# Split fp32r products and plain fp32 products in a two-layer cross-attention kernel

### What does this kernel compute?

```python
x = x + _L0_xattn_ref(_layernorm(x), ctx, ...)   # 32 heads of 32, 8 KV heads, softmax(q k / sqrt(32)) v, then wo
x = x + _L0_ffn_ref(_layernorm(x), ...)          # W_base, plus top 2 of 8 rank-16 experts
x = x + _L1_xattn_ref(_layernorm(x), ctx, ...)   # 32 heads of 128, 4 KV heads, keys = context + latents (1536)
x = x + _L1_ffn_ref(_layernorm(x), ...)          # top 16 of 64 rank-8 experts, no base matrix
```

### Which lines change?

All split products become one plain fp32 matmul each; the splits and their buffers go. Layer 0's packed scores keep their three fp32r parts. The weight ring gets four slots instead of two, the query weights two instead of one; the context stays in the on-chip memory between its uses instead of being loaded and split again, and keys and values no longer pass through device memory. In layer 1's attention, scores use four single banks (one maximum and one exponential for each 128 x 512), turned probabilities use two banks and are copied out by ScalarE (one in three) and VectorE (two in three), and the value product of a block comes two blocks after its transposes. Loops over batches and KV heads are unrolled.

```diff
-            def mm3(o, wh, wl, mh, ml, start, stop, check=True):
-                pe.matmul(o, wh, mh, start=start, stop=False, skip_group_check=not check)
-                pe.matmul(o, wh, ml, start=False, stop=False, skip_group_check=not check)
-                return pe.matmul(o, wl, mh, start=False, stop=stop, skip_group_check=not check)
...
-                            for o, wh, wl, mh, ml, opens, check in chunks[c][1](c, s, k):
-                                mm = mm3(o, wh, wl, mh, ml, first and opens, last, check)
+                            for o, stationary, moving, opens, check in bank(c, slot(w0 + c), k):
+                                mm = pe.matmul(o, stationary, moving, start=first and opens, stop=last, skip_group_check=not check)
...
-                        if u < UT - 1:
-                            pe.matmul(o, vw[:, g % 2, c, 0:VW], ph0[:, n % RP0, m], start=c == 0, stop=False)
-                            mm = pe.matmul(o, vw[:, g % 2, c, 0:VW], pl0[:, n % RP0, m], start=False, stop=False)
-                        else:
-                            mm = pe.matmul(o, vx[:, g % 2, i, 0:VW], ex[:, j % 2, m], start=False, stop=c == C0 - 1)
+                        mm = pe.matmul(ps[0:VW, OB0[j % 2], :], v0[:, c, q, :], e0[:, n % RE0, i * T:(i + 1) * T], start=c == 0, stop=c == C0 - 1)
...
+LEAD1, LAG1, SR1, RT1 = 4, 2, 4, 4
+TB1, PVB, QB = (4, 5), 6, 7
...
+                    def scores1(j, c):
+                        n = j * C1 + c
+                        t, k = c // 3, c % 3
...
+                        if n >= SR1:
+                            pe.wait_ge(e_done, chunk1(b, h, j, c) - SR1 + 1)
...
+                        pe.matmul(ps[:, n % SR1, :], q1[:, j % 2, t * P:(t + 1) * P], k1[:, h, k * 512:(k + 1) * 512],
+                                  start=True, stop=True).then_inc(s_ready, 1)
...
+                    for c in range(C1):
+                        scores1(0, c)
+                        if c < DC:
+                            q_project(1, [c])
+                    for c in range(4):
+                        scores1(1, c)
+                        q_project(2, [c])
...
+                        for c in range(C1):
+                            turn1(j, c)
+                            ahead = ahead1(j, c)
+                            if ahead is not None:
+                                scores1(*ahead)
+                            if c < 4 and j + 2 < R1:
+                                q_project(j + 2, [c + 4])
+                            if c >= 8 and j + 3 < R1:
+                                q_project(j + 3, [c - 8])
+                            pending.append((j, c))
+                            while len(pending) > LAG1 or pending[0][0] < j:
+                                pv1(*pending.pop(0))
+                            if c == 6:
+                                spread_inverses(j)
```

More of the change, by code:

```diff
@@ L183, in block_program @@
-        with ExitStack() as part:
+            cx = sb("cx", [P, DC, S], F32, part)
+            k0h = sb("k0h", [P, 2, S], F32R, part)
+            k0l = sb("k0l", [P, 2, S], F32R, part)
+        e1 = sb("e1", [P, 2 * TT, S1], F32)
+        with ExitStack() as part:
+            kp = sb("kp", [P, 3, S], F32R, part)
+            qp = sb("qp", [P, 2, R0, T], F32R, part)
+            qh = sb("qh", [P, KV0, T], F32R, part)
+            ql = sb("ql", [P, KV0, T], F32R, part)
+            v0 = sb("v0", [P, C0, KV0, VW], F32, part)
+            nmh = sb("nmh", [R0, T], F32R, part)
+            nml = sb("nml", [R0, T], F32R, part)
+            rb0 = sb("rb0", [P, T], F32, part)
+            low0 = sb("low0", [P, 2, T], F32, part)
@@ L184, in block_program @@
+        with ExitStack() as part:
+            k1 = sb("k1", [P, KV1, S1], F32, part)
+            v1 = sb("v1", [P, C1, KV1 * HD1], F32, part)
+            with ExitStack() as inner:
+                eT = sb("eT", [P, RT1, T], F32, inner)
+                q1 = sb("q1", [P, 2, T], F32, inner)
+                rb1 = sb("rb1", [P, T], F32, inner)
+                qw = sb("qw", [P, NQR, DC, P], F32, inner)
             bias_sb = sb("bias_sb", [P, D], F32, part)
@@ L446, in store @@
-                def store(i, acc, dst_h, dst_l):
-                    wait(acc_evac, b * NACC + (acc + 2))
-                    high, low = stage(i)
-                    sp.dma_start(dst_h, high.bitcast(F32)).then_inc(st_done[STAGE[i]], 16)
-                    sp.dma_start(dst_l, low.bitcast(F32)).then_inc(st_done[STAGE[i]], 16)
-                def wait_stores(first, last):
-                    for slot in sorted(set(STAGE[first:last])):
-                        wait(*stored(b, max(i for i in range(first, last) if STAGE[i] == slot)))
@@ new lines, in batch @@
+                    load_ctx(c)
+                    if c == 3:
+                        if b > 0:
+                            for t in range(TT):
+                                wait(ev_dve, (b - 1) * NED + D_ORDER.index(("bw", 2 * t + 1)) + 1)
+                                sp.dma_start(out[b - 1, t * P:(t + 1) * P], x[:, t, :]).then_inc(out_stored, 16)
+                            wait(out_stored, b * TT * 16)
+                        sp.dma_start(x[:, :, :], x_in[b].rearrange("(t p) d -> p t d", p=P)).then_inc(x_landed, 16)
@@ new lines, in pack_max, with store_sum @@
+                def pack_max(q):
+                    wait(mx0_done, item0(b, q, 2 * GT) + (2 if q + 1 < KV0 else 1))
+                    for r, row in ((0, nmh), (1, nml)):
+                        sp.dma_start(qp[NK0 + r:NK0 + r + 1, q % 2, :, :].bitcast(F32), row[:, :].bitcast(F32)).then_inc(m_packed[q % 2], 16)
+                def store_sum(q, j):
+                    wait(sum0_out, head0(b, q, j) + 1)
+                    sp.dma_start(sum0s[b:b + 1, q, j * T:(j + 1) * T], low0[HD0:VW, j % 2, :]).then_inc(sum0_stored[j % 2], 16)
@@ new lines, in load_sums, with store_inverses, load_inverses @@
+                def load_sums(q):
+                    wait(sum0_stored[0], sum0_count(b, q, 2))
+                    wait(sum0_stored[1], sum0_count(b, q, 3))
+                    sp.dma_start(sum0[:, :], sum0s[b, q].rearrange("(p n) -> p n", p=P)).then_inc(sum0_landed, 16)
+                def store_inverses(q):
+                    wait(inv0_done, b * KV0 + q + 1)
+                    sp.dma_start(inv0s[b, q].rearrange("(p n) -> p n", p=P), inv0[:, :]).then_inc(inv0_stored, 16)
+                def load_inverses(q):
+                    wait(inv0_stored, (b * KV0 + q + 1) * 16)
+                    if b * KV0 + q > 0:
+                        wait(act0_done, b * KV0 + q)
+                    for j in range(R0):
+                        sp.dma_start(rb0[j * HD0:(j + 1) * HD0, :],
+                                     inv0s[b:b + 1, q, j * T:(j + 1) * T].to_broadcast([HD0, T])).then_inc(rb0_landed, 16)
@@ L531, in _ @@
+                for q in range(4, KV0):
+                    load_g(G_Q0 + q, wq0_tile(q))
                 load_g(G_WO0, rows(wo0, 0))
+                load_g(G_WO0 + 1, rows(wo0, 1))
                 pack_max(0)
-                load_g(G_WO0 + 1, rows(wo0, 1))
-                wait(acc_evac, b * NACC + (A_Q0 + 9))
-                def next_q(g, j):
-                    if g + 2 < KV0:
-                        wait(st_ready, tile0(b, g, j, UT - 1) + 1)
-                        pack_q(g + 2, j)
@@ L542, in _ @@
[L542 to L568 removed]
+                load_g(G_WO0 + 2, rows(wo0, 2))
@@ new lines, in batch, with next_q @@
+                wait(ev_dve, b * NED + D_ORDER.index(("q0", 7)) + 1)
+                load_g(G_WO0 + 3, rows(wo0, 3))
+                def next_q(q, j):
+                    if q + 2 < KV0:
+                        wait(st_ready, tile0(b, q, j, UT - 1) + 1)
+                        pack_q(q + 2, j)
+                for q in range(KV0):
+                    if q > 0:
+                        next_q(q - 1, 3)
+                    if 0 < q and q + 2 < KV0:
+                        wait(st_ready, tile0(b, q, 0, 0))
+                        pack_k(q + 2)
+                    if q > 0:
+                        store_sum(q - 1, 2)
+                    next_q(q, 0)
+                    if q > 0:
+                        store_sum(q - 1, 3)
+                        load_sums(q - 1)
+                    next_q(q, 1)
+                    if q > 0:
+                        store_inverses(q - 1)
+                        load_inverses(q - 1)
+                    store_sum(q, 0)
+                    if q + 1 < KV0:
+                        pack_max(q + 1)
+                    next_q(q, 2)
+                    store_sum(q, 1)
@@ L653, in _, with load_wo1 @@
-                with sp.Fori(0, KV1 - 1) as h:
-                    head_weights(h, True)
-                head_weights(KV1 - 1, False)
+                for c in range(DC):
+                    load_g(G_KV1 + c, rows(w_kv1, c))
+                wait(ev_dve, b * NED + D_ORDER.index(("base", 7)) + 1)
+                load_q(0, 0)
```

(190 more changed lines are left out.)

1264 lines of the change are left out of this document (375 added, 889 removed).

### What did one profiled run look like?

One profiled execution on the slowest core, in us unless ns is written; L12 is line 12 of the kernel. 1 busy time (PEld: TensorE's weight loads), 2 busy tenths in 40 slices (PEclk: granted clock), 3 DMA queues, 4 the chain that ended last, 5 costly groups with the idle time before them and its releaser, 6 DMA issues.

```text
span 3782.0 us, 50720 instructions
## 1 busy us (share of the span) xinstructions
PE 3584.5 (95%) x16896; PEld 2804.7 (74%) x16896; DVE 1948.3 (52%) x2504; ACT 1767.7 (47%) x2487; POOL 1179.2 (31%) x591
## 2 busy tenths in 40 slices
PE   8999999899999999999889999998999999999998
PEld 7666678787787787787676656786877877877876
DVE  5666212455455455455556663124554554554555
ACT  3678522454354454454236785224543544544542
POOL 5688743111111111111256887431111111111112
PEclk9999999999999999999999999999999999999999
DMA  5111334202002002000251113342021020021002
GB/s 176 42 43 29 101 115 137 78 29 68 29 29 67 29 29 67 29 29 28 74 176 44 41 29 101 115 137 78 29 68 29 29 67 29 29 67 29 29 28 73
DMA packets 187100, 231.86 MB, mean 61 GB/s; under 512 B 19728, under 2 KB 128272, under 8 KB 186832
## 3 DMA queue, kind: packets, MB, share of 16 engines
q1 hardware_dynamic: 186832, 228.36, 19.2%
HBM read 181.64 MB, written 33.82 MB: 57 GB/s over the span
## 4 chain that ended last, share of the span: by engine, by line
issue 71%; POOL 27%; PE 1%; POOLq 0%; DVE 0%; ACT 0%; DVEq 0%
POOL pl L1308 10%; POOL gl L1308 9%; POOL qwl L1308 4%; POOL cl L1308 2%; POOL act L1369 0%; PE ps L672 0%; PE ps L673 0%; PE ps L674 0%; POOL x L1395 0%; POOL rstd L1322 0%; POOL vw L1340 0%; POOL kp L1349 0%; POOLq L1311 0%; PE ps L738 0%; POOL vx L1341 0%
## 5 line engine op out<-in xcount | busy, mean ns | idle before, releaser
L1066 ACT ACTIVATE ph<-ps 128x512 fp32r<-128x512 f32 x768 | 457.1, 598 | 811.3 <-PE ps L813 811.3
L1308 POOL TENSOR_TENSOR gl<-graw,gh 128x1024 fp32r<-128x1024 f32 (+1 forms) x204 | 420.7, 2063 | 1177.5 <-ACT gh L1066 1177.5
L1444 DVE TENSOR_TENSOR pl<-ps,ph 128x512 fp32r<-128x512 f32 x768 | 520.9, 685 | 391.3 <-ACT ph L1066 391.3
L1658 DVE TENSOR_REDUCE nmax<-ps 128x1 f32<-128x1536 f32 x256 | 449.8, 1757 | 388.6 <-PE ps L674 388.6
L1308 POOL TENSOR_TENSOR qwl<-qraw,qwh 128x1024 fp32r<-128x1024 f32 x64 | 152.4, 2381 | 1271.6 <-ACT qwh L1066 1271.6
L1066 ACT ACTIVATE gh<-graw 128x1024 fp32r<-128x1024 f32 (+1 forms) x204 | 188.5, 924 | 674.3 <-PE ps L674 632.6
L1308 POOL TENSOR_TENSOR pl<-e,ph 128x1024 fp32r<-128x1024 f32 x192 | 454.2, 2382 | 94.2 <-ACT ph L1150 93.2
L813 PE MATMUL ps<-ident,e 128*128 128x128 f32 x3072 | 457.4, 272 | 5.9 <-ACT e L1237 5.7
L813 PEld LDWEIGHTS ps<-ident,e 128*128 128x128 f32 x3072 | 380.0, 141 | 107.5 <-ACT e L1237 11.2
L1237 ACT ACTIVATE e<-ps,nmax 128x1536 f32<-128x1536 f32 x256 | 394.2, 1540 | 89.6 <-DVE nmax L1658 89.6
L1519 DVE TENSOR_REDUCE half<-ps 128x1 f32<-128x512 f32 x512 | 344.7, 687 | 116.1 <-PE ps L761 113.5
(11 more groups left out here) (179 smaller groups left out, 6477.0 us busy)
## 6 DMA issues: line engine op xcount, KB each, us to landing
graw<-in_wo_dram SPq DMA_DIRECT2D x80, 512.0 KB, 3.3
qraw<-in_wq_dram SPq DMA_DIRECT2D x64, 512.0 KB, 4.1
craw<-in_ctxT_dram SPq DMA_DIRECT2D x32, 512.0 KB, 3.7
graw<-in_w_kv_dram SPq DMA_DIRECT2D x48, 256.0 KB, 2.7
graw<-in_wq_dram SPq DMA_DIRECT2D x16, 512.0 KB, 4.5
qp<-qh SPq DMA_DIRECT2D x128, 64.0 KB, 2.0
graw<-in_wbase_dram SPq DMA_DIRECT2D x16, 512.0 KB, 3.4
graw<-in_w_kv_dram SPq DMA_DIRECT2D x16, 512.0 KB, 3.8
```

Of the source, the lines that this page charges most:

```text
L1066: return sc.activation(o, i, ACT.Copy, scale=scale)
L1308: return po.tensor_tensor(o, i, h.bitcast(F32), ALU.subtract)
L1444: return v.tensor_tensor(o, i, h.bitcast(F32), ALU.subtract)
L1658: v.tensor_reduce(nmax[:, j % 2, t:t + 1], ps[:, s_bank(j, t):s_bank(j, t) + 3, :].rearrange("p a n -> p (a n)"), X, ALU.max, negate=True) ...
```

### How fast was the old version?

| quantity | value |
|---|---|
| median of three runs | 3782.77 us (3780.81 to 3783.23) |
| the profiled execution's own time | 3783.91 us |
| its span | 3782.0 us |
| mean granted TensorE clock | 0.986 |
| VectorE, ScalarE, GpSimd busy | 1948.3, 1767.7, 1179.2 us |
| first terms of split products (L672), 512 columns | 3584 |
| first terms of split products (L672), 256 columns | 128 |
| transposes of layer 1's probabilities (L813), 128 columns | 3072 |

### What did the forecast say?

TensorE sets the end, busy 3,584.5 of 3,782.0 us, with about 198 us idle to give back. 3,783 + 735 (584 split products, 151 layer 0 values) - 145 (100 idle, 45 gaps and clock) = 4,373 us; predicted 4,370, between 4,290 and 4,450.

### Faster or slower?

Slower: a run takes 16.5% more time than it did.

The changed kernel takes 4,408.02 us (median of four runs, 4,407.13 to 4,409.85), the kernel before 3,782.36 us: a ratio of 1.1655, with a 95% interval from 1.1635 to 1.1675. The prediction was 4,370 us, between 4,290 and 4,450 us.

A forecast was written before the change was run, and what follows sets the result against it.

The forecast's parts named there:

- Reading the price from the few plain products that the kernel before already had: Layer 0's last pair of each head: two plain fp32 products held the array 1.72 us, so 0.86 us a product.
- the 592 ns that the profile shows for one of the two records of a product: Rival: one fp32 record prices a whole product, below 0.70 us, giving about 3,390 us; chance of faster 0.02.
- 584 us for the products: Split products, 3,648 of full width, each cost about 0.16 us more on TensorE as plain fp32: 584 us added.
- 45 us for gaps and clock: On TensorE, some 45 us given back for gaps behind transposes and a fuller clock.
- 100 had been forecast: TensorE's idle time: 100 us of the 198 us given back.
- 151 had been forecast: Layer 0's value products: 384 go from two terms at 0.47 us to 0.86 us each, 151 us added.
- two banks would do for turned probabilities: Layer 1's attention: a step takes over 2 us, enough for its evictions, so two banks should do.
- hold little more than one row tile: Layer 1: four score banks hold little more than one row tile, so head groups' starts should wait for score maxima.
- a wait at the start of each head group: Layer 1: the start of each of the eight head groups should wait for score maxima; no separate size given.

### Why was the prediction right, and where 38 us were missed?

**The main cause.** The kernel is slower because TensorE bounds it and a product of 512 columns costs 0.86 us of its time in plain fp32, against 0.70 us as three fp32r terms of high and low halves. TensorE's busy time rose by 752 us, from 3,584.5 to 4,336.4. Two runs show this price, one from each kernel: plain fp32 scores in layer 1 alone made the kernel before 130 us slower (768 products, 0.169 us each), and three fp32r terms for the same scores made the changed kernel 122 us quicker (0.159 us each). Reading the price from the few plain products that the kernel before already had, by the start of the matmul behind them and not by the 592 ns that the profile shows for one of the two records of a product, was the step that carried the forecast: the record would have called the change a gain.

**The terms, sized.** I added up, in both timelines, the time from each TensorE record's start to the next one's, without the idle time that the trace marks. All 3,712 products outside layer 0's attention, with all transposes, went from 3,015.5 to 3,534.9 us: 519 us more, where 584 us for the products less 45 us for gaps and clock, 539 us, had been forecast. (The two are taken together, since the gap at a change from transposes to products is counted now with one, now with the other.) The mean granted clock rose from 0.986 to 0.996. Marked idle time fell from 177.4 to 54.3 us, and the first matmul began at 7.4 instead of 12.0 us: 128 us back, where 100 had been forecast. Layer 0's attention went from 573.0 to 805.0 us: 232 us more, where 151 had been forecast. The sum, 519 + 232 - 128 = 623 us, is the difference of the spans (4,405.6 - 3,782.0) to within rounding. So the 38 us are what is left of larger misses: layer 0's attention cost 81 us more than forecast, the other products 20 us less, and 28 us more of the idle time came back. That these partly cancel was luck, and the 45 us for gaps and clock had been put down without a working.

**The step that failed: layer 0's value products.** For the products of probabilities and values in layer 0's attention the forecast took 0.86 us each and left the score matmuls between them at their price. That missed 81 us, and the cause of nearly all of it is shown: the value products lost their 97-column stationary operand (high half, low half and ones side by side) for one of 33 columns, while the scores around them keep 128. In the trace the weight load at each border between the two starts only with its own matmul, and a period of two value products and four scores takes 2.97 us instead of 2.65. There are 252 such pairs of borders: 81 us at 0.32 us each. With 99 columns, 66 of them unused, the same kernel took 4,327.09 us, 81 us less; with 66 columns 4,324.62 us; with 64 columns 4,414.68 us. In the traces, layer 0's attention fell from 805.0 to 731.8 us with 99 columns and to 728.9 us with 66, so 73 to 76 of the 81 us are this; the other 5 to 8 us were not traced. What costs the time is the change between a stationary operand of at most 64 columns, half of what the scores take, and one beyond it. The change between plain fp32 and fp32r is not the cause: in the kernel before, with 97 columns, plain fp32 in the rest of the value products cost 115 us, less than the 151 us of array time that I had put down for it, and the runs with 66 and 99 columns keep every change of type and still win the time back. The Trainium skill states in "TensorEngine Tiling (Array Packing)", section "Key Properties", that changing the tiling mode drains TensorE. A loss that comes and goes between 64 and 66 columns would fit that, at 0.32 us for a change there and back, but no row of these traces names a mode, so that this is what happens is not shown.

**The banks of layer 1.** That two banks would do for turned probabilities was right: with one the kernel took 4,419.33 us, 11 us more. That four score banks "hold little more than one row tile" was right too, but the price put on it, a wait at the start of each head group, was drawn for four banks only: the changed kernel waits there eight times, 7.4 us in all. With three score banks the wait came at nearly every row tile and the kernel took 4,940 us, 532 us more, which I had expected to be under 30 us. Of these 532 us, 431 are waits for exponentials that the trace marks (438 us against 7.4); the other 100 us or so are longer spacings on TensorE. The step that failed there is the count of slack, in two places. The first score of a tile needs the maximum of all three scores of the tile before and its first exponential; at the start of a head group that takes 2.81 us from the start of the third score, and with three banks TensorE has one step to fill that time, with four it has two. This is 145 us of the waits. The larger part, 293 us, is at the third score of a tile: with three banks its bank is freed by an exponential that ScalarE does only after copying out turned probabilities, whose transposes TensorE has just done. This is read from the trace and the program's order; no run moved that copy.

**What is open.** Plain fp32 in the kernel before's split value products cost 115 us and not 151. Layer 0's attention grew by 126 us in that trace, 0.33 instead of 0.39 us a product, and marked idle time fell by 19 us (177.4 to 158.5); why the two-term steps that it replaced had taken longer than two spacings was not found. A single fp32r term in place of a plain fp32 score in layer 1 saved 0.57 us of TensorE's time a product instead of 0.63, and why was not found.

### What carries over to other kernels?

Where TensorE is busy for 95% of the span, price a change by the spacing of its matmuls (0.86 us for a plain fp32 product, 0.70 us for three fp32r terms) and give back no more than its idle time; a leaner preparation on the other engines cannot pay for more passes. When an operand becomes narrower, look at what its neighbours on TensorE are: padding 33 stationary columns to 66 with unused neighbours won 83 us here. Count banks by the chain that frees them, with the order in which the emptying engine does its other work: one bank of scores was worth 532 us, one bank of turned probabilities 11.

### What did the runs show of the hardware that was not expected?

A stationary operand of 33 or 64 columns between matmuls of 128 columns goes with weight loads that are not pulled ahead at either border; the loss is 0.32 us for the pair of borders, between 64 and 66 columns it vanishes (4,414.68 against 4,324.62 us), and no wait in the trace names it: TensorE counts as busy. It is seen only in the loader's rows and in the spacing.
